# Mamba stage of a Mamba, expert and Griffin layer chain: statistics and dt ahead of the blocks, decays from broadcast sums, convolution in PSUM, SiLU on ScalarE

### What is the reference?

```python
# x: (1, 2048, 256); heads = 8 of 64 columns, state = 128, taps = 4
u = layernorm(x)
z, xBC, dt = split(u @ W_in.T, [512, 768, 8])
xBC = silu(sum(pad(xBC)[:, w:w + l] * conv_w[:, w] for w in range(4)) + conv_b)
xs, B, C = split(xBC, [512, 128, 128])
dt = softplus(dt + dt_bias)
dA_cs = cumsum(dt * -exp(A_log))                  # within a chunk
L = exp(where(causal, dA_cs[i] - dA_cs[j], -inf))  # per head
y_diag = (C @ B.T * L * dt) @ xs
y_off = exp(dA_cs) * (C @ state_before)
state = exp(dA_cs[last]) * state + B.T @ (exp(dA_cs[last] - dA_cs) * dt * xs)
y = (y_diag + y_off + Dp * xs) * silu(z)
x = x + rmsnorm(y) * norm_w @ W_out.T
# next layer: layernorm(x) @ router, sigmoid, best expert of 8
```

### What was edited?

The mean and variance of all 16 input tiles are taken before the blocks, and the normalized rows are written by ScalarE (Identity with scale and bias) instead of VectorE, for the stage's input and for the router's rows. dt, its softplus and the sums of dA are computed in two batches (tiles 0 to 3, then 4 to 15) instead of once a block. The sums of a batch are transposed, stored to DRAM, and read back for each tile broadcast to all partitions (8 rows of 128); GpSimd masks this 128x1024 tile with an affine select, and ScalarE takes Exp head by head with the negative sum as bias. `pe_D`, `pool_tri` and the separate masking of the `C B` product go; M is written over L. The first tap is written in place in the projection's PSUM bank, the other taps are added there, and ScalarE reads the bank with Silu. SiLU of z is one Silu on ScalarE. The halo copy becomes one a block, on GpSimd. The experts' weights are loaded in parts between the broadcasts, and some new buffers lie in the space of the last experts' weights. All eight blocks are unrolled, so no loop is left in the stage.

```diff
+    def act_R0(act, s):
+        act.wait_ge(nmr_done, after(s + 1))
+        rows_free(act, s)
+        for t in range(2):
+            act.activation(rows(s)[:, t, :], x[:, 2 * s + t, :], ACT.Identity, scale=rstd[:, t, :],
+                           bias=nmr[:, t:t + 1]).then_inc(xs_done, 1)
...
+        BATCH = ((0, 4), (4, NT))
+        batch_of = lambda g: 0 if g < BATCH[0][1] else 1
...
+        early = w["down"][:, E - 3, :, :].rearrange("p k d -> p (k d)")
+        dtw = early[:, 0:72 * NH].rearrange("p (i n) -> p i n", i=6)
+        dt, dA = sb("dt", [P, NT * NH]), early[:, 72 * NH:84 * NH]
+        sums, grown = sb("sums", [P, 3, NT * NH]), sb("grown", [P, 3, NT * NH])
+        less = sb("less", [P, NT * NH])
+        csT = [early[0:(t1 - t0) * NH, 84 * NH + k * P:84 * NH + (k + 1) * P] for k, (t0, t1) in enumerate(BATCH)]
+        csb_both = w["down"][:, E - 2:, :, :].rearrange("p a k d -> p a (k d)")
+        csb = [csb_both[:, q, :] for q in range(2)]
+        cs, decay, fade, total = sums[:, 0, :], grown[:, 0, :], grown[:, 1, :], grown[:, 2, :]
...
-        def pe_small(pe, s, q):
-            pe.wait_ge(dt_step, at(s, NDT))
-            pe.matmul(b[2][:, 32:48], tri_le[:, :], dA[:, :], start=True, stop=True)
-            pe.matmul(b[2][:, 48:64], ones[:, :], dA[:, :], start=True, stop=True).then_inc(small_ps, 1)
...
+        def pe_cums(pe, k):
+            n = n_cols(k)
+            pe.wait_ge(dt_step, at(k, NDT))
+            if k:
+                pe.wait_ge(x_done, after(1))
+            for i, tri in enumerate((tri_le, tri_gt, ones)):
+                last = pe.matmul(chain_bank[k][:, (1 + i) * n:(2 + i) * n], tri[:, :], dA[:, 0:n], start=True, stop=True)
+            last.then_inc(sums_ps, 1)
...
+        def pe_csT(pe, k):
+            pe.wait_ge(less_done, after(k + 1))
+            pe.transpose(chain_bank[k][0:n_cols(k), 384:512], cs[:, batch_cols(k)], ident[:, :]).then_inc(csT_ps, 1)
...
-        def pe_D(pe, s, q, t):
+        def pe_cb(pe, s, t):
             g = 2 * s + t
-            pe.wait_ge(tri_done, after(g + 1))
-            pe.wait_ge(y2_done, after(g))
-            for k in range(2):
-                if k:
-                    pe.wait_ge(S_done, after(g + 1))
-                last = pe.matmul(b[3 + k][:, :], tri_gt[:, :], dA_tri[t][:, 4 * k:4 * k + 4, :].rearrange("p h t -> p (h t)"),
-                                 start=True, stop=True)
...
-            pe.matmul(b[4][:, :], bt[:, :], xw[:, :], start=True, stop=True).then_inc(st_ps, 1)
...
+            pe.wait_ge(y1_done, after(g + 1))
+            pe.matmul(b[7][:, :], bt[:, :], xw[:, :], start=True, stop=True).then_inc(st_ps, 1)
...
+        def pe_before(pe):
+            pe_A(pe, 0)
+            pe_A(pe, 1)
+            pe_xbc(pe, 0, 0)
+            pe_dt(pe, 0)
+            pe_xbc(pe, 0, 1)
+            pe_xbc(pe, 0, 2)
+            pe_cums(pe, 0)
+            pe_csT(pe, 0)
+            pe_A(pe, 2)
...
+            pe_xt(pe, s, 0)
+            pe_cb(pe, s, 0)
+            if s == 0:
+                pe_A(pe, 3)
+                pe_A(pe, 4)
+            if s == 1:
+                pe_cums(pe, 1)
+            if s:
+                pe_ygT(pe, s - 1, 1)
+            pe_z(pe, s, 0)
+            pe_yoff(pe, s, 0)
+            if s == 0:
+                pe_A(pe, 5)
+                pe_A(pe, 6)
...
+        def act_xn(act, s):
+            act.wait_ge(nmr_done, after(1 + batch_of(2 * s)))
+            act.wait_ge(xnT_ps, after(s - 1))
+            for t in range(2):
+                g = 2 * s + t
+                act.activation(xn[s % 2][:, t, :], x[:, g, :], ACT.Identity, scale=rstd[:, g:g + 1],
+                               bias=nmr[:, g:g + 1]).then_inc(xn_done, 1)
...
-                i = act.activation(h[:, blk + j, :], bank[:, j, :], ACT.Identity,
-                                   scale=conv_w[:, blk + j, TAPS - 1:TAPS], bias=conv_b[:, blk + j:blk + j + 1])
-            i.then_inc(tap0_done, 1)
-        def act_tanh(act, s, q, g):
+                act.activation(bank[:, j, :], bank[:, j, :], ACT.Identity, scale=conv_w[:, blk + j, TAPS - 1:TAPS],
+                               bias=conv_b[:, blk + j:blk + j + 1]).then_inc(tap0_done, 1)
...
+            act.activation(xc[s % 2][:, blk:blk + 2, :].rearrange("p j t -> p (j t)"), xbc_bank[g][:, :], ACT.Silu).then_inc(
+                xc_done, 1)
...
+            for hd in range(NH):
+                i = act.activation(L[t][:, hd, :], csb[t][:, hd * P:(hd + 1) * P], ACT.Exp,
+                                   bias=less[:, g * NH + hd:g * NH + hd + 1])
...
-            act.activation(zs[:, :], b[5][:, :], ACT.Tanh, scale=0.5).then_inc(tz_done, 1)
...
+            act.activation(sz[t][:, :], b[5][:, :], ACT.Silu).then_inc(sz_done, 1)
...
+        def dve_stats(v, t0, t1):
+            v.wait_ge(x_loaded[t0 // 4], 16)
+            for t in range(t0, t1):
+                v.bn_stats(stats[:, t, :], x[:, t, :]).then_inc(stats_done, 1)
+            for t in range(t0, t1):
+                wait_apart(v, waits_passed, stats_done, after(t + 1))
                 v.bn_aggr(mv[:, t, :], stats[:, t, :]).then_inc(mv_done, 1)
...
-                    v.scalar_tensor_tensor(out=h[:, blk, :], in0=xpre[:, blk, tap:tap + ST], scalar=conv_w[:, blk, tap:tap + 1],
-                                           in1=h[:, blk, :], op0=ALU.mult, op1=ALU.add).then_inc(conv_step, 1)
...
-            v.tensor_copy(xpre[:, blk:blk + 2, 0:TAPS - 1], xpre[:, blk:blk + 2, ST:ST + TAPS - 1]).then_inc(
-                halo_done, 1)
-        def dve_silu(v, s, q, g):
-            blk = 2 * g
-            v.wait_ge(tanh_done, at(s, 3, g + 1))
-            v.wait_ge(yoff_ps, after(2 * s - 2))
-            v.scalar_tensor_tensor(out=xc[q][:, blk:blk + 2, :], in0=th[:, g % 2, :, :], scalar=1.0,
...
+                    v.scalar_tensor_tensor(out=bank[:, j, :], in0=xpre[:, blk, tap:tap + ST], scalar=conv_w[:, blk, tap:tap + 1],
+                                           in1=bank[:, j, :], op0=ALU.mult, op1=ALU.add).then_inc(conv_step, 1)
...
-        def dve_cbm(v, s, q, t):
-            g = 2 * s + t
-            v.wait_ge(bt_done, after(g + 1))
-            v.tensor_tensor(cbm[:, :], b[6][:, P:2 * P], tri_le[:, :], ALU.mult).then_inc(cbm_done, 1)
...
-            v.tensor_tensor(M[:, :, :], L[:, :, :], cbm[:, :].unsqueeze(1).to_broadcast([P, NH, P]),
...
+            v.tensor_tensor(L[t][:, :, :], L[t][:, :, :], b[6][:, P:2 * P].unsqueeze(1).to_broadcast([P, NH, P]),
...
-            v.scalar_tensor_tensor(out=zs[:, :], in0=zs[:, :], scalar=1.0, in1=b[5][:, :], op0=ALU.add,
-                                   op1=ALU.mult).then_inc(zs_done, 1)
...
-        def pool_tri(g_, s, q, tiles=(0, 1)):
-            g_.wait_ge(dt_step, at(s, NDT))
-            for t in tiles:
-                g_.wait_ge(D_ps, after(2 * s - 1 + t))
-                g_.tensor_tensor(dA_tri[t][:, :, :], tri_le[:, :].unsqueeze(1).to_broadcast([P, NH, P]),
-                                 heads(dA[:, t * NH:(t + 1) * NH], P), ALU.mult).then_inc(tri_done, 1)
...
+        def pool_mask(g_, s, t):
+            g_.wait_ge(csb_in[t], 16 * s + 16)
+            g_.affine_select(out=csb[t], in_=csb[t], compare_op=ALU.is_ge, fill=-1e30, base=0, pattern=[[0, NH], [1, P]],
+                             channel_multiplier=-1).then_inc(mask_done, 1)
...
-            with e.Fori(1, NS // 2 - 1) as i:
-                body(e, 2 * i, 0)
-                body(e, 2 * i + 1, 1)
...
+        def sp_cs_out(sp, k):
+            sp.wait_ge(csT_done, after(k + 1))
+            sp.dma_start(c["csd"][batch_cols(k), :], csT[k][:, :]).then_inc(cs_out, 16)
+            sp.wait_ge(cs_out, 16 * (k + 1))
+        def sp_csb(sp, g):
+            sp.wait_ge(L_done, after(g - 1))
+            sp.dma_start(csb[g % 2], c["csd"][head_cols(g), :].rearrange("h t -> (h t)").partition_broadcast(P)).then_inc(
+                csb_in[g % 2], 16)
...
-                load_experts(sp)
+                load_expert_part(sp, 1)
+                sp_cs_out(sp, 0)
+                sp_csb(sp, 0)
+                sp_csb(sp, 1)
+                zero_slots(sp)
+                sp_csb(sp, 2)
+                sp_csb(sp, 3)
+                load_expert_part(sp, 2)
+                sp_cs_out(sp, 1)
+                sp_csb(sp, 4)
+                sp_csb(sp, 5)
+                load_expert_part(sp, 3)
+                for g in range(6, NT):
+                    sp_csb(sp, g)
+                sp.wait_ge(L_done, after(NT))
```

More of the change, by code:

```diff
@@ L163, in router_stage @@
     is_last = lambda s: isinstance(s, int) and s == NS - 1
-    rows = lambda s: last_rows if is_last(s) else xs
+    rows = rows_of or (lambda s: last_rows if is_last(s) else xs)
     sb = m.sb
@@ L436, in mamba_phase @@
             x_wait=lambda v, s: v.wait_ge(x_done, at(s, 2)),
[L438 to L441, removed]
+            pe_wait_x=lambda pe, s: pe.wait_ge(x_done, at(s, 2) if s == NS - 1 else at(s, 2, 3)),
```

(348 more changed lines are left out.)

376 lines of the change are left out of this document (150 added, 226 removed).

### What did one profiled run look like?

How to read it: one execution, slowest core, us unless ns; L and a number is a source line. 1 busy time by engine, 2 the same in 40 slices (tenths; PEclk the granted TensorE clock), 3 DMA queues, 4 the chain that set the end, 5 groups by cost and what they waited for, 6 DMA issues and landing times. The chain is left out here.

```text
span 988.8 us, 13380 instructions
## 1 busy us (share of the span) xinstructions
PE 780.5 (79%) x3250; PEld 558.3 (56%) x3251; DVE 523.0 (53%) x1262; ACT 318.8 (32%) x667; POOL 317.1 (32%) x457
## 2 busy tenths in 40 slices
PE   3688889798898835999964389889898773999980
PEld 2465566465665522666643278778787662666650
DVE  1778898878988540222213446767775533222212
ACT  1344344342342210222223354355643431222210
POOL 2353574565655522300002334533452211000006
PEclk8698798897897857999986689999999896999995
DMA  6970000000000026111110000000000002111115
GB/s 185 354 265 1 1 12 1 11 11 0 11 12 1 12 72 174 43 47 42 42 37 22 11 11 11 22 12 21 11 22 12 11 11 70 42 42 42 42 48 170
DMA packets 46111, 48.70 MB, mean 49 GB/s; under 512 B 10792, under 2 KB 39088, under 8 KB 46064
## 3 DMA queue, kind: packets, MB, share of 16 engines
q1 hardware_dynamic: 31056, 30.84, 9.9%
q0 software_dynamic: 3168, 8.65, 2.8%
q10 hardware_dynamic: 11840, 8.68, 2.8%
HBM read 31.00 MB, written 17.17 MB: 49 GB/s over the span
## 5 line engine op out<-in xcount | busy, mean ns | idle before, releaser
L1273 DVE TENSOR_TENSOR f_h<-f_sg,f_b 128x512 f32<-128x512 f32 x42 | 28.9, 688 | 138.9 <-PE f_b L1232 138.9
L1467 PE MATMUL gb<-g_x1nT,g_up_W 128*128 128x256 f32 x384 | 89.2, 390 | 6.0 <-ACT g_x1nT L1563 6.0
L1232 PE MATMUL f_b<-gate,f_xT 128*128 x168 | 85.7, 634 | 3.4 <-issue 2.2
L824 DVE SCALAR_TENSOR_TENSOR h<-xpre,conv_w,h 128x256 f32<-128x256 f32 x144 | 82.4, 639 | 9.7 <-ACT h L679 9.6
L1467 PEld LDWEIGHTS gb<-g_x1nT,g_up_W 128*128 128x128 f32 x384 | 73.6, 195 | 17.9 <-ACT g_x1nT L1563 5.9
L1247 PE MATMUL f_b<-down,f_hT 128*128 x336 | 81.3, 385 | 2.3 <-DVE f_hT L1275 1.9
L1232 PE MATMUL f_b<-up,f_xT 128*128 x168 | 79.5, 596 | 0.0
L1275 DVE COPY f_hT<-f_b 128x512 f32<-128x512 f32 x42 | 29.0, 692 | 77.0 <-PE f_b L1239 77.0
L1247 PEld LDWEIGHTS f_b<-down,f_hT 128*128 128x128 f32 x336 | 61.6, 194 | 10.1 <-issue 3.2
L528 PE MATMUL mb<-dA_tri,tri_gt 128*128 128x512 f32 x64 | 45.8, 855 | 20.1 <-DVE y L905 11.2
L1965 POOL DMA_INDIRECT gx<-slots_out,pos_i x16 | 15.2, 951 | 141.5 <-DMA slots_out<-f_y 136.9
(11 more groups left out here) (322 smaller groups left out, 1633.7 us busy)
## 6 DMA issues: line engine op xcount, KB each, us to landing
f_xin<-slots_in SPq DMA_DIRECT2D x46, 128.0 KB, 2.0
slots_out<-f_y ACTq DMA_DIRECT2D x42, 128.0 KB, 1.7
gate<-in_L_ffn_gate_w_dram SPq DMA_DIRECT2D x1, 4096.0 KB, 23.5
up<-in_L_ffn_up_w_dram SPq DMA_DIRECT2D x1, 4096.0 KB, 30.0
down<-in_L_ffn_down_w_dram SPq DMA_DIRECT2D x1, 4096.0 KB, 33.4
slots_out<-zeros SPq DMA_DIRECT2D x1, 3200.0 KB, 11.8
x<-in_L_attn_a_u_dram ACTq DMA_DIRECT2D x4, 512.0 KB, 10.1
out_dram<-x SPq DMA_DIRECT2D x8, 256.0 KB
```

Source lines behind the costliest of these rows:

```text
L824: v.scalar_tensor_tensor(out=h[:, blk, :], in0=xpre[:, blk, tap:tap + ST], scalar=conv_w[:, blk, tap:tap + 1], in1=h[:, blk, :], op0=ALU.m ...
L1232: last = pe.matmul(bank[:, :], xT[:, k, :], w[name][:, bass.ds(ex, 1), k, :].rearrange("p a f -> p (a f)"), start=(k == 0), stop=(k == KD ...
L1273: v.tensor_tensor(h[:, :], sg[:, :], b[2][:, :], ALU.mult).then_inc(h_done, 1)
L1467: last = pe.matmul(up_banks[f % 3][:, half * ST:(half + 1) * ST], w[name][:, k, f * P:(f + 1) * P], x1nT[:, k, :], start=(k == 0), stop=(k ...
```

### What were the times without the change?

| | value |
|---|---|
| median of three runs | 995.05 us (991.69 to 995.85) |
| span of the profiled execution | 988.8 us |
| TensorE busy (matmul) | 780.5 us, 79% |
| VectorE busy | 523.0 us, 53% |
| ScalarE busy | 318.8 us, 32% |
| GpSimd busy | 317.1 us, 32% |
| mean granted TensorE clock | 0.881 of full speed |

### Faster or slower?

The edit cost 4.2% of the run time.

The changed kernel takes 1035.5 us (1033.7 to 1038.5), the kernel before 993.4 us beside it: a ratio of 1.042 with a 95% interval of 1.038 to 1.046. It is slower. The span of its profiled execution is 1033.9 us.

What follows compares the result with a forecast made beforehand. The prediction took TensorE to bound each Mamba block at 30 us instead of 37.4, saving about 59 us over eight blocks, with about 5 us lost at the start: 995 - 59 + 5 = 941 us, range 912 to 970.

Steps and rivals of the forecast that it cites:

- 26 us of TensorE work: Mamba block: TensorE works about 32 us; dropping difference matmuls (5.8 us) leaves about 26 us a block.
- some 4 us of waits: Mamba block: TensorE's waits, put at some 4 us on top of its 26 us of work.
- 30 us in all: Mamba block: bounded by TensorE, 30 us instead of 37.4; eight blocks save about 59 us.
- VectorE was forecast at 18 us a block: Mamba block: VectorE left with some 18 us of a block's 37, so it no longer bounds the block.
- the savings that the forecast lists: VectorE, per block: 2.8 us convolution steps, 4.3 SiLU products and router rows, 8 dt chain, statistics, z product and mask.
- ScalarE was forecast at 20: Mamba block: ScalarE takes normalized rows, short Exps and table switches, from about 14 us to an estimated 20.
- A convolution step with an operand in PSUM: VectorE: 480 ns a step instead of 636; 18 steps a block save 2.8 us.
- A lengthening of 5 us: Start of the Mamba stage: sums through DRAM and back and more statistics first, about 5 us lost.
- The rival that was named: Mamba blocks: broadcast, GpSimd mask, eight Exps and M in ScalarE's order pace 38 us or more; about 1005 us; slower 0.07.

### Why was the prediction wrong?

**The main cause.** The change made the kernel slower because of the order of work in TensorE's queue, not because of what it computes. Two pieces in that queue wait for another engine's late result, and everything behind them waits too. The transposes of the gated rows share a PSUM bank with the C B product of the next tile, which is now issued ahead of them and read from PSUM by VectorE's M; the rank matmuls of the routing, which number the rows of each expert, stand ahead of the diagonal sums and wait for GpSimd's count. In a block of 44.5 us these took 7.4 and 4.6 us of TensorE's 12.6 us of idle time. With the C B product in another bank alone the kernel took 986.1 us, with the rank matmuls behind the sums alone 998.7 us, and with both 951.5 us, against 1035.5 us as changed and 993 to 995 us before. Two moves that leave out no work turn a loss of 4% into a gain of 4%.

**The step that failed.** The forecast gave a block 26 us of TensorE work and some 4 us of waits, 30 us in all. It gives no working for the 4 us; they match the kernel before, whose block of 38 us held 4 to 5 us of idle TensorE. But those waits belonged to the old order. There, the transposes of the gated rows came ahead of C B, a 0.28 us product on VectorE took C B out of its bank, and the routing's steps on VectorE came before a tile's M, not behind a convolution. The change took that product away and reversed both orders: the transposes (`pe_ygT`) waited for `cbm_done, after(g + 1)`, and now wait for `M_done, after(min(g + 2, NT))`, the M of the next tile. Followed through the new queues, that wait can be read off: for a block's first tile C B, a table load and eight Exps on ScalarE, the copy of the transposed B, M, and only then the transposes; for its second tile a convolution on VectorE stands in front of M in the same way. The order weighs more than the missing product. In one traced block M starts 0.1 us after ScalarE's copy of the transposed B ends and takes 1.22 us, so the old product in its place would have shortened the wait of 3.96 us there by about 1 us, an estimate from these rows. In place of some 4 us of waits the runs showed 12.6 us in a block as changed, and 4.6 us with both pieces moved.

**The second size that came with it.** The 26 us of work held only at a high clock. TensorE's 126 matmuls of a block took 31.9 us at a mean granted clock of 0.77, and 26.0 us at 0.94 with both pieces moved. Of the 13.9 us a block between the two, 7.9 us are idle time (12.57 less 4.63) and 5.9 us the same matmuls running slower. In the changed kernel the clock stood at 0.50, its 1.2 GHz level, from the end of the rank wait at 231.8 us to 247.0 us, through the diagonal sums, the next wait at the bank and into the z matmuls behind it (columns as in the earlier trace rows, the clock third from the end):

```profile
231.80:238.00 6.20, 6.17 (x23) 5.06 (x24) 0.69 (x1) 1.09 (x2) 0.00 (x0) 0.50 0.00 0
238.00:242.50 4.50, 1.64 (x8) 1.34 (x6) 4.32 (x9) 0.88 (x2) 2.04 (x2) 0.50 0.00 0
242.50:247.00 4.50, 3.90 (x8) 2.26 (x9) 1.91 (x7) 1.21 (x3) 1.25 (x4) 0.50 0.00 0
```

Behind the wait at the bank before it, four z matmuls took 3.38 us. With both pieces moved, one of a block's two groups of four takes 1.88 us; the other, behind a remaining wait of 1.25 us, still takes 3.62 us:

```profile
197.31 1.88 PE L586 MATMUL mb<-winT,xnT 128*128 128x512 f32 x4
...
210.50 3.62 PE L586 MATMUL mb<-winT,xnT 128*128 128x512 f32 x4 [1.25 <-ACT xt L780]
```

The Trainium skill's page "TensorE: Matmul & The Clock Gate", in "HAM oscillation — how this bites in real kernels", describes a kernel whose waits for a DMA put the engine back to its lower clock each time, so that the next group of matmuls starts slow. The traces agree that waits, here for other engines, cost more than their own length: with 7.9 us of idle time less, a block gave back 13.9. But a wait's length alone does not tell when the clock falls: with both pieces moved, the stretch behind a rank wait of 1.93 us ran at 1.00 (2.4 GHz), and the one behind the wait of 1.25 us at 0.53:

```profile
194.10:199.00 4.90, 4.45 (x21) 2.89 (x22) 4.90 (x10) 3.06 (x7) 2.89 (x5) 1.00 0.00 0
210.50:214.00 3.50, 3.50 (x5) 1.44 (x6) 1.22 (x1) 3.50 (x12) 2.13 (x4) 0.53 0.47 150
```

**What was right.** The sizes of the work were right. VectorE was forecast at 18 us a block and measured 18.9, though the savings that the forecast lists, taken from the 32 us that it read, leave 17; ScalarE was forecast at 20 and measured 20.7; TensorE at 26, which it reached with both pieces moved. A convolution step with an operand in PSUM was put at 480 ns and took 481. With both pieces moved a block took 30.65 us, where 30 was forecast. So the forecast of 941 us comes near the kernel with the two pieces moved (951.5 us), not the one that was built. That its 4 us of waits came back there as 4.6 is partly luck, for they are other waits than in the kernel before: 1.9 us for the rank count and 1.3 for ScalarE's copy are the largest.

**The start.** A lengthening of 5 us was forecast, since sums go through DRAM. Tile 0's M came at 48.5 us, where it had come at 51.3, so that path did not lengthen the start. But the first output tile came at 79.1 us instead of 69.6. In between, TensorE's queue now also carries the transposes of later tiles, where it waited 4.3 and 2.2 us for ScalarE's copies, and the dt matmuls of twelve tiles, 5.4 us in one stretch; no run takes these out one by one. The 9.5 us stay with the moves: 79.1 us with both.

**The rival that was named.** The forecast's way to a slower kernel was ScalarE's chain of Exps pacing each block. With both pieces moved the same Exps and table loads ran, and a block took 30.65 us. What is left of it is a wait of z for ScalarE's copy, 1.3 us a block there. The named rival was in part in the right place, since the Exps stand in front of the first tile's M, but the price came from who waited: a queue that had other work to do.

What was not tried: bringing back the product that took C B out of its bank, or putting ScalarE's copies ahead of its Exps.

### What carries over to other kernels?

When a change lowers the work of the engines at their limit, the order of the queues can be the next bound: for each piece that moved, list what it waits for and what stands behind it, above all where two tenants share a PSUM bank and the piece that freed it early has gone or moved. Don't carry a wait time over from the kernel before when the order changes. If the time goes up while the busy times of the busiest engines fall, read the waits of the busiest one first; moving one piece behind work that does not need it costs no instruction.

### What did the runs show of the hardware?

Waits of TensorE cost more than their length here. With the rank matmuls moved, TensorE's idle time in a block fell from 12.57 to 10.43 us and the block by 6.9 us, as the granted clock went from 0.77 to 0.86 and the matmuls behind the old wait ran faster: the diagonal sums took 272 ns each instead of 347. The price did not go by length: with C B in the other bank alone, idle time fell by more, to 6.9 and 7.7 us in two blocks, and the clock rose to 0.82 and 0.86 only.

VectorE's operations on SBUF alone had been uneven in the kernel before: groups of six convolution steps took 2.46 us or 5.84 us.

```profile
28.50 2.46 DVE L824 SCALAR_TENSOR_TENSOR h<-xpre,conv_w,h 128x256 f32<-128x256 f32 x6 [7.33 <-ACT h L679]
38.37 5.84 DVE L824 SCALAR_TENSOR_TENSOR h<-xpre,conv_w,h 128x256 f32<-128x256 f32 x6
38.41 3.93 POOL L986 TENSOR_TENSOR dA_tri<-tri_le,dA 128x1024 f32<-128x1024 f32 x2 [18.01 <-DVE dA L869]
```

Of the 13 groups up to 173 us, the four slow ones (5.23 to 5.84 us) ran beside 3.8 to 3.9 us of GpSimd's products of 128x512 and 128x1024; beside the nine at 2.46 to 2.47 us GpSimd was idle or had only small operations and scatters. With the running sum in PSUM the mean step took 481 ns, and the group at 239.39 us took 2.44 us though GpSimd ran 128x512 products for 2.04 us of it. That points to GpSimd as the neighbour that slowed the old ones; no run isolates it.
